# Self-attention of a decoder layer: the layer norm on ScalarE, reordered ends, and the low parts of rotated queries and keys on GpSimd

### What does this kernel compute?

```python
def _layernorm(x, axis=-1, eps=1e-05):
    m = jnp.mean(x, axis=axis, keepdims=True)
    v = jnp.var(x, axis=axis, keepdims=True)
    return (x - m) / jnp.sqrt(v + eps)
...
qkv = hidden_states @ w_qkv
...
q = q * cos + _rotate_every_two(q) * sin
k = k * cos + _rotate_every_two(k) * sin
scores = jnp.einsum('bhqd,bhkd->bhqk', q, k) / jnp.sqrt(jnp.float32(HD))
scores = jnp.where(causal, scores, NEG_INF)
probs = jax.nn.softmax(scores, axis=-1)
attn = jnp.einsum('bhqk,bhkd->bhqd', probs, v)
return attn @ w_out
...
x = x + _L0_attn_ref(_layernorm(x, axis=-1), L0_attn_w_qkv, L0_attn_w_out)
```

### What does the change do?

ACT writes `y` for all batches but the first, as scale times row plus shift, in slot 2; POOL forms the shift (minus mean times reciprocal deviation) in two more small steps. POOL takes the four `qk_low` of a batch, a pair right behind each odd normalisation; the reciprocal deviation moves to slot 1 behind the first pair. On DVE both halves of the statistics move to slot 0, and the second residual sum moves up behind the reciprocals of slot 1. SP asks for the rows of batch b + 3 instead of b + 2, since they are free a body earlier. At the start, PE waits for high weights first and for low ones only ahead of the pass that reads them, ACT turns `y` before it rounds the second weights, and DVE splits the third and fourth weights later. At the end, the loads of w_q and w_k move from body 15 into body 14, ahead of the last pair of `stacked`, and ACT takes the weight magnitudes of piece 15 at the end of body 14. Two more bodies are written out instead of looped.

```diff
@@ engine orders @@
-            with engine.Fori(1, B // 2 - 1) as j:
+            with engine.Fori(1, B // 2 - 2) as j:
...
@@ SP @@
-                    sp.wait_ge(y_ready, 2 * b + 2)
-                    sp.dma_start(x_in[p][:], token_rows(x_rows, b + 2)).then_inc(x_loaded[p], 16)
+                if ahead3:
+
+                    sp.wait_ge(y_ready, 2 * b + 4)
+                    sp.dma_start(x_in[1 - p][:], token_rows(x_rows, b + 3)).then_inc(x_loaded[1 - p], 16)
...
+                if static and b == B - 2:
+
+                    for n, w in enumerate((w_q, w_k)):
+                        sp.wait_ge(w_abs_ready, B - 1 + n)
+                        sp.dma_start(w_raw[n][:], w.rearrange("(c p) n -> p c n", p=128)).then_inc(next_w_loaded, 16)
                 if ahead:
                     stack(b + 1, 1)
...
@@ POOL @@
+                pool.wait_ge(rstd_ready, b + 1)
+                nc.gpsimd.tensor_tensor(shift[p][:], mean_var[p][:, :, 0:1], rstd[p][:], ALU.mult).then_inc(shift_step, 1)
+                pool.wait_ge(shift_step, 2 * b + 1)
+                nc.gpsimd.tensor_tensor(shift[p][:], shift[p][:], minus_one[:], ALU.mult).then_inc(shift_step, 1)
...
+            def qk_low(b, c):
+
+                pool.wait_ge(qk_hi_ready, 4 * b + c + 1)
+                nc.gpsimd.tensor_tensor(parts[c // 2][:, 1:4:2, c % 2, :], rope_sum[c % 2][:].rearrange("p (n s) -> p n s", n=2),
+                                        parts[c // 2][:, 0:4:2, c % 2, :].bitcast(F32), ALU.subtract).then_inc(qk_lo_ready, 1)
...
@@ ACT @@
+            def layernorm(b, p):
+
+                act.wait_ge(shift_step, 2 * b + 2)
+                act.wait_ge(yt_psum, 2 * b)
+                for t in range(2):
+                    nc.scalar.activation(y[:, t, :], x_in[p][:, t, :], ACT.Identity, bias=shift[p][:, t, :],
+                                         scale=rstd[p][:, t, :]).then_inc(y_ready, 1)
...
-                    if last and s == 0:
+                    if s == 2 and ahead2:
+                        layernorm(b + 2, p)
+                    if static and b == -1 and s == 2:
+                        weights_high(3)
+                    if static and b == B - 2 and s == 3:
                         for m in range(3):
-                            magnitudes(b, p, m)
+                            magnitudes(B - 1, 1 - p, m)
...
@@ PE @@
                 for k, (i, j) in enumerate([(0, 0), (1, 0), (0, 1)]):
-                    if k == 2 and low_ready is not None:
-                        pe.wait_ge(*low_ready)
+                    for low in ((), (left_low,), (right_low,))[k]:
+                        if low is not None:
+                            pe.wait_ge(*low)
...
                 if isinstance(b, int) and b == 0 and c == 0:
-                    pe.wait_ge(w_lo_ready, n + 1)
+                    pe.wait_ge(w_hi_ready, n + 1)
+                    weight_low = (w_lo_ready, n + 1)
```

More of the change, by code:

```diff
@@ L105, in self_attention @@
         rsums = [sb(f"rsums{n}", [T, 2 * G], F32) for n in range(2)]
+        shift = [sb(f"shift{n}", [T, 2, 1], F32) for n in range(2)]
+        minus_one = sb("minus_one", [T, 2, 1], F32)
         w_abs = [sb(f"w_abs{n}", [128, 3], F32) for n in range(2)]
@@ L168, in whole_run @@
             body(1)
-            with engine.Fori(1, B // 2 - 1) as j:
+            with engine.Fori(1, B // 2 - 2) as j:
                 body(2 * j, parity=0)
                 body(2 * j + 1, parity=1)
-            body(B - 2)
-            body(B - 1)
-            body(B)
+            for b in range(B - 4, B + 1):
+                body(b)
         @block.sync
@@ L209, in body @@
                 static = parity is None
-                here, ahead, ahead2, before, before2 = (not static or 0 <= b + n < B for n in (0, 1, 2, -1, -2))
-                if here and ahead2:
-                    sp.wait_ge(y_ready, 2 * b + 2)
-                    sp.dma_start(x_in[p][:], token_rows(x_rows, b + 2)).then_inc(x_loaded[p], 16)
+                here, ahead, ahead3, before, before2 = (not static or 0 <= b + n < B for n in (0, 1, 3, -1, -2))
+                if ahead3:
+                    sp.wait_ge(y_ready, 2 * b + 4)
+                    sp.dma_start(x_in[1 - p][:], token_rows(x_rows, b + 3)).then_inc(x_loaded[1 - p], 16)
                 if here:
@@ L309, in body @@
                         rope(b + 1, g + 1)
-                    if g == 2 and ahead2:
+                    if g % 2 and ahead:
+                        qk_low(b + 1, g - 1)
+                        qk_low(b + 1, g)
+                    if g == 1 and ahead2:
                         reciprocal_std(b + 2, p)
-                if here:
+                if here and not (static and b == B - 1):
                     add_magnitudes(b, p)
+                if static and b == B - 2:
+                    add_magnitudes(B - 1, 1 - p)
             whole_run(pool, body)
@@ L430, in split_weights, with statistics @@
                                         ALU.subtract).then_inc(w_lo_ready, 1)
-            def statistics(b, p, halves=(0, 1)):
+            def statistics(b, p):
                 dve.wait_ge(x_loaded[p], 16 * (b // 2 + 1) if isinstance(b, int) else 8 * b + (16 - 8 * p))
-                for t in halves:
+                for t in range(2):
                     nc.vector.bn_stats(bn[:, t, :], x_in[p][:, t, :]).then_inc(bn_step, 1)
@@ L532, in body @@
                         maxima(4 * b + s, s % 2)
-                    if s % 2 == 0 and ahead:
+                    first_rope = static and b == -1 and s == 2
+                    if s % 2 == 0 and ahead and not first_rope:
                         rope(b + 1, s)
@@ L604, in project_qk, with project_tokens @@
                                [lambda k, r=r: r[:, k, :] for r in (yt_hi, yt_lo)], range(KC),
-                               (yt_lo_ready, 2 * b + 2) if first else None)
+                               weight_low, (yt_lo_ready, 2 * b + 2) if first else None)
                 if n == 1:
                     last.then_inc(qk_psum, 1)
-            def project_tokens(left, block, t, half):
+            def project_tokens(left, block, t, half, weight_low=None):
                 return product(work[1 - t][0:T, :],
@@ L613, in project_tokens @@
                                [lambda k, w=w: w[block][:, k, :] for w in (w_hi, w_lo)],
-                               range(half * KC // 2, (half + 1) * KC // 2))
+                               range(half * KC // 2, (half + 1) * KC // 2), None, weight_low)
             def fold_query_key(m):
@@ L624, in project_v @@
             def project_v(b, t, half):
+                weight_low = None
                 if isinstance(b, int) and b == 0 and t == 0 and half == 0:
-                    pe.wait_ge(w_lo_ready, 3)
-                last = project_tokens((yt_hi, yt_lo), 2, t, half)
+                    pe.wait_ge(w_hi_ready, 3)
+                    weight_low = (w_lo_ready, 3)
+                last = project_tokens((yt_hi, yt_lo), 2, t, half, weight_low)
                 if half == 1:
```

67 lines of the change are left out of this document (28 added, 39 removed).

### Where does the old version spend its time?

How to read it: one execution, slowest core, us unless ns; L and a number is a source line. 1 busy time by engine, 2 the same in 40 slices (tenths; PEclk the granted TensorE clock), 3 DMA queues, 4 the chain that set the end, 5 groups by cost and what they waited for, 6 DMA issues and landing times. The chain is left out here.

```text
span 1499.3 us, 30151 instructions
## 1 busy us (share of the span) xinstructions
PE 1402.9 (94%) x10322; PEld 1117.1 (75%) x10322; DVE 1076.0 (72%) x2049; ACT 787.2 (53%) x2067; POOL 454.3 (30%) x703
## 2 busy tenths in 40 slices
PE   5899999999999999787999999999996899999998
PEld 4788888888888888557999999999995455555553
DVE  5677776777777777436777677677764788898895
ACT  2566555555555555534443443344341566666664
POOL 3566665666666666210000000000000111111110
PEclk9999999999999999798999999999999899999999
DMA  6666666666666666518767656655642522112211
GB/s 194 175 155 159 154 158 147 153 153 154 154 153 154 155 153 153 173 70 221 201 195 210 206 176 204 208 173 182 213 130 75 192 68 80 63 63 71 76 63 42
DMA packets 110368, 220.32 MB, mean 147 GB/s; under 512 B 12832, under 2 KB 44048, under 8 KB 110320
## 3 DMA queue, kind: packets, MB, share of 16 engines
q1 hardware_dynamic: 110320, 219.70, 51.9%
HBM read 132.61 MB, written 28.31 MB: 107 GB/s over the span
## 5 line engine op out<-in xcount | busy, mean ns | idle before, releaser
L349 ACT ACTIVATE sa_probs<-sa_scores,sa_neg_max 112x224 f32<-112x224 f32 x256 | 118.9, 465 | 161.5 <-DVE sa_neg_max L478 161.5
L282 POOL TENSOR_TENSOR sa_probs<-sa_probs,sa_rsums 112x896 f32<-112x896 f32 x64 | 114.3, 1786 | 98.7 <-DVE sa_rsums L483 98.7
L487 DVE COPY sa_probs_t<-sa_turned 112x336 f32<-112x336 f32 x128 | 64.2, 502 | 106.5 <-PE sa_turned L668 106.5
L1595 ACT ACTIVATE ff_gate<-ff_gate_psum,ff_scale_gate 128x512 f32<-128x512 f32 x112 | 74.1, 686 | 102.6 <-PE ff_gate_psum L1792 95.0
L42 POOL TENSOR_TENSOR rs_tmp<-mean_var,newton 112x2 f32<-112x2 f32 x32 | 6.2, 195 | 388.3 <-DVE mean_var L1194 383.0
L272 POOL TENSOR_TENSOR sa_swapped<-sa_swapped,sa_sin 128x448 f32<-128x448 f32 x64 | 75.6, 1181 | 154.4 <-DVE sa_swapped L466 154.4
L1792 PE MATMUL ff_gate_psum<-ff_gate_w,ff_y_t 128*128 128x512 bf16 x448 | 116.7, 383 | 4.3 <-DMA ff_up_w<-w_ternary 4.3
L1798 PE MATMUL ff_up_psum<-ff_up_w,ff_y_t 128*128 128x512 bf16 x448 | 115.9, 381 | 0.0
L1320 PE MATMUL ca_bank<-ca_pt_hi,ca_ctx_hi 125*128 125x224 f32 x384 | 106.2, 277 | 1.5 <-DVE ca_pt_lo L1239 1.5
L1320 PE MATMUL ca_bank<-ca_pt_lo,ca_ctx_hi 125*128 125x224 f32 x384 | 105.2, 274 | 0.0
L1320 PE MATMUL ca_bank<-ca_pt_hi,ca_ctx_lo 125*128 125x224 f32 x384 | 104.9, 273 | 0.0
(11 more groups left out here) (180 smaller groups left out, 4412.9 us busy)
## 6 DMA issues: line engine op xcount, KB each, us to landing
sa_stacked<-sa_parts SPq DMA_DIRECT2D x512, 112.0 KB, 2.3
ca_ctx_t_raw<-in_context_t SPq DMA_DIRECT2D x32, 750.0 KB, 8.3
ca_ctx_raw<-in_context SPq DMA_DIRECT2D x32, 750.0 KB
sa_w_raw<-in_w_pieces SPq DMA_DIRECT2D x16, 768.0 KB, 5.2
ca_w_piece<-in_w_pieces SPq DMA_DIRECT2D x16, 768.0 KB, 5.1
x_in<-in_x SPq DMA_DIRECT2D x16, 448.0 KB, 3.9
sa_x_res<-in_x SPq DMA_DIRECT2D x16, 448.0 KB, 4.7
x<-sa_x_out SPq DMA_DIRECT2D x16, 448.0 KB, 5.7
```

The source lines that it names most:

```text
L282: nc.gpsimd.tensor_tensor(probs[gp][:, :, 0:2 * T], probs[gp][:, :, 0:2 * T], late, ALU.mult)
L349: nc.scalar.activation(probs[gp][:, h, 0:2 * T], scores[0:T, h, 0:2 * T], ACT.Exp, bias=neg_max[gp][:, G + h:G + h + 1], accum_out=sums[gp ...
L487: nc.vector.tensor_copy(probs_t[gp][:, h, :], turned[1][0:T, 0:3 * T]).then_inc(turned_dve, 1)
L1595: nc.scalar.activation(gate[c % 2][:], gate_psum[c % 2][:], ACT.Silu, scale=scale_gate[p][:]).then_inc(gate_ready, 1)
```

### How long did it take before?

| | |
|---|---|
| median of 3 runs | 1500.31 us (1498.19 to 1502.08) |
| the profiled execution, own time | 1501.35 us, of which span 1499.3 |
| PE busy | 1402.9 us, 94% |
| DVE, ACT, POOL busy | 1076.0, 787.2 and 454.3 us |
| self-attention | to about 661 us of the span |

### Did it help?

Change in run time: -2.6%.

The median went from 1500.05 to 1460.51 us, a ratio of 0.9736 with an interval of 0.9719 to 0.9753; 1459 was forecast. The profiled execution took 1462.07 us (span 1460.3).

| start on PE | before | after | gained up to there | gained in the stretch |
|---|---|---|---|---|
| first scores | 42.21 | 37.76 | 4.45 | 4.45 |
| turning of `y` in body 1 | 75.60 | 75.03 | 0.57 | -3.88 |
| turning of `y` in body 14 | 566.72 | 531.01 | 35.71 | 35.14, 13 bodies of 2.70 |
| first matmul of cross-attention | 664.40 | 621.21 | 43.19 | 7.48 |
| end of the span | 1499.3 | 1460.3 | 39.0 | -4.2 |

The account below looks back on a forecast made before the run. PE, busy almost the whole span, was taken as the bound, losing time to two DVE waits and at both ends. 33.9 - 1.4 + 3.1 + 6.0 = 41.6 us off 1501.35 gave 1459.8, or 1459 against the median; range 1453 to 1474.

Parts of the forecast that it names:

- The waits that go: Equal batches: PE's waits for `y` and the residual sum vanish, 2.42 us in each of 14 batches, 33.9 us.
- The low parts on POOL: POOL, behind odd normalisations: 1.15 us each, 2.3 a pair; transfers keep 1.1 to 1.9 us, third normalisation 0.2 to 1.0.
- POOL late: Rival, batches: POOL becomes the late engine; a little, 1470 us (with ACT late 0.20); much, 1493 (with only ends gaining 0.07).
- ACT late: Rival, batches: ACT takes DVE's place, 8 to 14 us lost, 1467 to 1473 us; chance 0.20 together with POOL slightly late.
- slower: Rival, SP's 16 transfers: low parts at 3.7 us each make every batch 1.6 us longer, 1513 us; chance 0.03.
- the rule: Skill page: two-input work about twice as slow on GpSimd, so a low part would cost POOL 2.65 us, not 1.15.
- What the statistics cost in slot 0: DVE, slot 0: maxima start 1.1 us later against 0.99 cover; 0.1 us lost per batch, 1.4 in all.
- The start: First projection 1.5 to 2.4 us earlier, transfers 1.3; first scores near 39.1, a gain of 3.1 us (1.8 to 4.2).
- The end: End of self-attention: w_k wait and slow product go, 6.4 us, less 0.4 for ACT: 6.0 us (3.5 to 6.4).
- May wait for their piece to land: Last batch: ACT's magnitudes may wait for their weight piece; with w_k's load order, 0.4 us taken, 0 to 2 kept.
- The scaling named for the magnitudes: ACT, last batch: three magnitudes priced by the scaling used for `y`, a 336-column copy at 0.45 us; about 0.63 each.
- The sum: Whole kernel: 33.9 - 1.4 + 3.1 + 6.0 = 41.6 us gained, forecast 1459; bounds 29.5 to 44.5 us.

Follow-up runs that it names:

- the doubling run: The changed kernel with every low part computed twice by POOL, the first time into a free tile: 1484.77 us, ratio 0.9901.
- second pass of `y`: The changed kernel with ACT computing the layer norm's last step twice, the first time into a tile nobody reads: 1465.38 us, ratio 0.9767.

### Why the prediction came out where it did

*The waits that go: the right two, a little small, and one cause not shown.* Both waits are gone, and each came back when its part was undone, the residual sum's longer than before and with a second wait beside it. A batch gained 2.70 us over 13 bodies, where 2.42 less 0.1 stood. From start to start in the two batches shown, the turning gave 0.99 and 0.68 where 0.92 and 0.62 were put, the residual sum 0.89, and the products behind the turning another 0.12 that the step left out. Of the 0.1 for the statistics 0.05 shows: the lot at 300.60 takes 0.79 in place of 0.74. That the low parts were drawn out beside POOL the step saw; that `y` was drawn out too, to 3.12, it did not, and gave `y`'s place in the list as the cause.

*The low parts on POOL: right.* 1.12 to 1.15 each, odd normalisation 1.68 + 0.94 = 2.62 as hoped, transfers with 1.7 left (1.1 to 1.9 forecast) and the third normalisation with 0.84 (0.2 to 1.0), the first to give way in the doubling run. POOL late, ACT late, slower: none came, and PE's granted clock over the span did not fall (0.978, before 0.977). The page GPSIMD Engine Reference of the Trainium skill, section Engine selection, has two-input work about twice as slow on GpSimd; 1150 against 615 ns, 1.9 times, agrees, for DVE alone. I said that the rows speak against it; they did so only for a DVE beside the normalisation, and the price that I worked out by the rule, twice 1.33, took that blocked pace for DVE's own.

*What the statistics cost in slot 0: mis-sized in the first batch.* That step priced all batches alike, 0 to 0.3 each. Batch 0 has no output projection on PE in slot 1, and there the second lot starts 2.64 behind the first instead of 1.19: 1.45 lost. It is 2.65 as well where the first lot takes 0.79 (second pass of `y`), so this is not the clock.

*The start: the first scores better than forecast, the gain not kept.* They came 4.45 earlier, 0.25 over the upper end of 4.2, and are ended by the transfers as forecast; these began at 25.60, 2.07 earlier where 1.3 was taken. The step stopped there. By body 1 only 0.57 was left: 2.04 went to the lower clock up to the first turning, 1.45 to the statistics. Where the first scores came some 2 us later, body 1 turned at 75.05 to 76.16 all the same, so the first scores were the wrong place to measure the gain. Undoing the order alone costs 3.4 by the median.

*The end: 6.0 forecast.* From body 14's turning on 7.48 were gained; less one batch of 2.70, 4.8. Undoing it alone costs 5.5. Both lie in the range of 3.5 to 6.4. "May wait for their piece to land" was the right cause for the shortfall, at 2.2 us of late exponentials and not 0.4, just over the 2 that was allowed; with that wait gone 1.0 of it came back. The scaling named for the magnitudes gives 0.69 each and not the 0.63 written there; they took 0.61 to 0.63.

*The sum.* Start 0.6 instead of 3.1, batches 37.8 (14 of 2.70) instead of 32.5, end 4.8 instead of 6.0: 43.2 in the traces for a forecast of 41.6, and 39.5 by the medians. The errors have both signs and partly cancel: that 1460.5 came so near 1459 is in part luck.

*What the prediction did not see:* that the parts hang together. It priced the low parts' move by the 0.88 us that they cost before; with `y` and the statistics moved, leaving them on DVE costs 3.2 a batch.

### What carries over to other kernels?

Before work is given to a slower engine, look at the same instruction's spread of durations on the old one: 1.15 and 2.65 us for one pair in one kernel says that a neighbour blocks it, and another moment on the same engine may do as well. Once the waits are gone, price each part of a change with the others in place: room that one part uses is room that another made. At the ends of a pipeline, where PE has less to do, a shorter gap need not be time won.

### What did the runs show of the hardware that was not expected?

DVE's passes with POOL beside them stretch more than the 2.65 for a pair suggested: two low parts took 1.15 alone and up to 3.05 beside a normalisation, whose second part went from 0.94 to 1.32. `y`, with one full operand and two columns, is stretched as well: 2.98 for a pair in slot 2 and 3.23 in slot 3, where a half takes 0.54 in cross-attention, and ACT's pair 1.51 in slot 2. The Trainium skill, page SBUF — State Buffer, section Who interferes with whom, has the two engines share one pair of ports as an exclusive lock, and ACT outside of it; the rows agree.

PE's lower clock level outlasted a gap of 2.83 us as it did one of 5.03: products took 1.05 instead of 0.62 until 580 in the one and until 579 in the other, so that 1.37 of the 2.39 us won up to the scores of slot 1 were lost again.
